# A fused attention and gated-expert layer: a head's normalisation on POOL, DVE's order and the transposes of y changed

**Profiler page.** One profiled execution on the slowest core, in us unless ns is written; L12 is line 12 of the kernel. 1 busy time (PEld: TensorE's weight loads), 2 busy tenths in 40 slices (PEclk: granted clock), 3 DMA queues, 4 the chain that ended last, 5 costly groups with the idle time before them and its releaser, 6 DMA issues.

```text
span 753.0 us, 11131 instructions
## 1 busy us (share of the span) xinstructions
PE 696.5 (92%) x3680; PEld 588.8 (78%) x3680; DVE 586.8 (78%) x1110; ACT 404.7 (54%) x1033; POOL 368.0 (49%) x325
## 2 busy tenths in 40 slices
PE   6796999999999999999999999999999999877697
PEld 5675878788888878788878787878888788666565
DVE  6768787979687798987886888887778889976532
ACT  3665556666555566565555666665565556532200
POOL 5545456363463656452555646362735552736400
PEclk8998999999999999999999999999999999999979
DMA  7112012111011011201011011111100101000011
GB/s 248 57 30 70 15 29 55 31 42 30 15 29 44 17 53 29 57 15 34 24 29 32 26 43 42 43 29 29 29 26 31 29 1 57 29 0 1 0 43 70
DMA packets 15608, 28.45 MB, mean 38 GB/s; under 512 B 1856, under 2 KB 2112, under 8 KB 15552
## 3 DMA queue, kind: packets, MB, share of 16 engines
q1 hardware_dynamic: 15552, 27.75, 12.6%
HBM read 25.64 MB, written 2.10 MB: 37 GB/s over the span
## 4 chain that ended last, share of the span: by engine, by line
PE 63%; DVE 21%; issue 7%; ACT 6%; POOL 2%; DMA 1%; SPq 0%; ACTq 0%; POOLq 0%
PE pj L353 9%; PE pj L355 9%; PE pj L354 9%; PE ob L353 5%; PE ob L354 5%; PE ob L355 5%; DVE probs L944 5%; DVE rope_sin L903 3%; PE tz L436 3%; DVE window L920 3%; PE pv L355 2%; PE pv L353 2%; PE pv L354 2%; DVE window L928 2%; DVE row_min L935 2%
## 5 line engine op out<-in xcount | busy, mean ns | idle before, releaser
L658 ACT ACTIVATE probs<-window,row_min 128x128 f32<-128x128 f32 x256 | 101.0, 395 | 172.2 <-DVE row_min L935 172.2
L353 PE MATMUL ob<-wo_hi,oT_hi 128*128 128x512 f32 x256 | 102.0, 398 | 1.6 <-DVE oT_lo L953 1.4
L353 PE MATMUL pj<-xT_hi,wq_hi 128*128 128x512 f32 x256 | 100.0, 391 | 1.1 <-DVE v_lo L894 0.6
L354 PE MATMUL ob<-wo_lo,oT_hi 128*128 128x512 f32 x256 | 100.6, 393 | 0.0
L355 PE MATMUL ob<-wo_hi,oT_lo 128*128 128x512 f32 x256 | 100.0, 391 | 0.0
L354 PE MATMUL pj<-xT_lo,wq_hi 128*128 128x512 f32 x256 | 99.8, 390 | 0.0
L355 PE MATMUL pj<-xT_hi,wq_lo 128*128 128x512 f32 x256 | 99.7, 390 | 0.0
L754 POOL TENSOR_TENSOR wo_lo<-raw,wo_hi 128x512 fp32r<-128x512 f32 x34 | 45.8, 1357 | 108.1 <-ACT wo_hi L589 108.1
L589 ACT ACTIVATE rope_sin<-pj 64x512 f32<-64x512 f32 x128 | 75.8, 592 | 35.4 <-PE pj L355 34.0
L944 DVE TENSOR_TENSOR probs<-probs,inv_sum 128x512 f32<-128x512 f32 x64 | 83.6, 1305 | 2.2
L795 POOL TENSOR_TENSOR own_hi<-zT_hi,own_keys 128x512 fp32r<-128x512 f32 x48 | 62.7, 1306 | 36.7 <-ACT zT_hi L589 36.7
(11 more groups left out here) (198 smaller groups left out, 1888.9 us busy)
## 6 DMA issues: line engine op xcount, KB each, us to landing
raw<-in_wq SPq DMA_DIRECT2D x32, 256.0 KB, 2.7
raw<-in_wo SPq DMA_DIRECT2D x32, 256.0 KB, 2.6
resid<-in_x SPq DMA_DIRECT2D x8, 256.0 KB, 5.2
raw<-in_wk SPq DMA_DIRECT2D x8, 256.0 KB, 2.7
raw<-in_wv SPq DMA_DIRECT2D x8, 256.0 KB, 2.5
layer_out<-probs SPq DMA_DIRECT2D x8, 256.0 KB, 2.0
raw<-in_w_base SPq DMA_DIRECT2D x4, 256.0 KB, 3.5
ag_sb<-in_a_gate SPq DMA_DIRECT2D x1, 274.0 KB, 5.2
```

What stands on the lines that cost most here:

```text
L353: nc.tensor.matmul(dst, lhs[0], rhs[0], start=start, stop=False)
L354: nc.tensor.matmul(dst, lhs[0], rhs[1], start=False, stop=False)
L658: last = nc.scalar.activation(probs[:, u % 2, i, j, :], window[:, i, :], ACT.Exp, bias=row_min[:, s % SMALL, i:i + 1], scale=-1.0, accum_o ...
```

**Timings so far.**

| what | value |
|---|---|
| median of three runs | 754.18 us |
| the profiled execution, its own time | 754.81 us |
| its span | 753.0 us |
| mean granted TensorE clock | 0.98 |
| PE busy | 696.5 us (92%) |
| DVE busy | 586.8 us (78%) |
| ACT busy | 404.7 us (54%) |
| POOL busy | 368.0 us (49%) |
| chain that ended last | PE 63%, DVE 21%, issue 7%, ACT 6% |

**Reference program.**

```python
x = x + attention(layernorm(x), wq, wk, wv, wo)
#   q, k rotated; scores masked to j <= i and j > i - 128
#   attn = softmax(scores); out = (attn @ v) @ wo
x = x + ffn(layernorm(x))
#   base = y @ W_base.T + b_base
#   gate = softmax(y @ W_gate.T), less a threshold, cut at 0, renormalised
#   moe = sum over experts of gate * ((y @ A.T) @ B) * 2
```

**Modification.** The product of a head's probabilities with its inverse sums moves from DVE to POOL, where it stands in the next slot, behind the rotary work of keys, v_diff and vd_low, and ahead of weight_low and own_parts. DVE keeps the inverse and takes it before q_low. On DVE take_own of the first pair comes before q_cos, zT_low behind the first minimum, and y_low ahead of the copies. On TensorE out_projection comes ahead of transpose_y.

```diff
@@ tensor
+                if s >= 5:
+                    out_projection(s - 5)
                 if SLOTS - 2 <= s < SLOTS + 4:
                     transpose_y(s - SLOTS + 2)
-                if s >= 5:
-                    out_projection(s - 5)
@@ gpsimd
+            def normalise(s):
+                u, j = unit_of(s), s % PER_GROUP
+                pool.wait_ge(inv_ready, s + 1)
+                e = probs[:, u % 2, :, j, :]
+                nc.gpsimd.tensor_tensor(e, e, inv_sum[:, s % SMALL, :].unsqueeze(2).to_broadcast([P, QB, P]), ALU.mult)\
+                    .then_inc(probs_ready, 1)
...
                     vd_low(group_of(unit_of(s - 4)) // 2 * 2 + batch_of(unit_of(s - 4)))
+                if 0 < s <= SLOTS:
+                    normalise(s - 1)
                 for at, _, _ in weights_at(s):
                     weight_low(at)
@@ vector
-            def normalise(s):
-                u, j = unit_of(s), s % PER_GROUP
+            def inverse(s):
                 dve.wait_ge(exp_done, 2 * s + 2)
                 nc.vector.reciprocal(inv_sum[:, s % SMALL, :], row_sum[:, s % SMALL, :]).then_inc(inv_ready, 1)
-                dve.wait_ge(inv_ready, s + 1)
-                e = probs[:, u % 2, :, j, :]
-                TT(e, e, inv_sum[:, s % SMALL, :].unsqueeze(2).to_broadcast([P, QB, P]), ALU.mult)\
-                    .then_inc(probs_ready, 1)
...
+                if SLOTS - 1 <= s:
+                    y_low(s - SLOTS + 1)
+                if s < SLOTS:
+                    take_own(s, 0)
                 if s + 1 < SLOTS:
                     q_cos(s + 1)
-                if s < SLOTS:
-                    take_own(s, 0)
-                if 4 <= s < SLOTS + 4:
-                    zT_low(s - 4)
-                if SLOTS - 1 <= s:
-                    y_low(s - SLOTS + 1)
                 if s < SLOTS:
                     take_before(s, 0)
                     take_own(s, 1)
                     lowest(s, 0)
+                if 4 <= s < SLOTS + 4:
+                    zT_low(s - 4)
+                if s < SLOTS:
                     take_before(s, 1)
...
+                if s < SLOTS:
+                    inverse(s)
                 if s + 1 < SLOTS:
                     q_low(s + 1)
-                if s < SLOTS:
-                    normalise(s)
```

**After the run.** New time over old: 1.0042, so close to no change.

The changed kernel takes 757.69 us (median of 15 runs, 754.61 to 760.12) where the kernel before takes 754.06 us (15 runs, 753.13 to 757.2): 1.0042 times as long, 95% interval 1.0027 to 1.0057. The profiled execution of the changed kernel took 755.82 us, with a span of 754.0 us, so it is one of the quicker ones: what the median has on top does not all show in it.

What follows compares the result with a forecast made beforehand. TensorE was taken to limit the long middle, and a ring of dependent steps each slot at the end. Terms 5.6 - 5.3 - 5.0 - 0.5 = -5.2 us took 754.2 to 749.0 us, range 742 to 757.

Steps and rivals of the forecast that it cites:

- vd_low stands in front of the product at seven boundaries: Every second boundary of four-head groups in the middle: vd_low precedes the product on POOL, charged 0.8 us each, +5.6 us.
- the other six boundaries lose their whole wait: Middle boundaries without vd_low ahead of the product: TensorE's wait for the normalised probabilities should vanish, 5.3 us less.
- The middle is a draw: Long middle stretch, bound by TensorE: +5.6 us at seven boundaries set against -5.3 us at the other six.
- the end gives 5.0 us: Last slots: the output projection, put ahead, covers the transposes' waits of 2.13, 1.46 and 1.46 us; 5.0 us go.
- 0.5 us more since DVE has less to do: Two last slots of scores, bound by DVE: each loses a 0.7 us product; 0.5 us kept, as POOL slows DVE.
- The strongest way to slower: Fourth slot: POOL's added 1.3 us per head stretches DVE's chain to the exponentials; 13 waits grow about 1 us, 762 us.

**Why the prediction was wrong.**

The forecast was 749 us, 5 us faster, in a range of 742 to 757; it became 757.7 us, just above that range and 3.6 us slower than before.

**The main cause.** The product that TensorE waits for was put on POOL behind vd_low, the low part of the values' differences, which is due in the same slot at every second boundary of units. POOL takes its instructions in order: with the inverse ready at 435.16 us it waited for vd_low's input until 436.1, ran vd_low for 1.82 us and started the product at 437.90. TensorE's wait there grew from 1.48 to 2.34 us. With only these two instructions of POOL exchanged, the kernel took 731.87 us, 25.8 us less than as changed and 22 us less than before the change. So with the product ahead of vd_low the whole change is a gain of 3%, and the product's place in POOL's order turned it into a loss.

**That vd_low stands in front of the product at seven boundaries, 0.8 us each: right.** It was read from POOL's order in the diff and from one vd_low in the trace. Measured 0.86 us each, 6.0 us in all. That the number fits so well is in part luck: vd_low started 0.4 us later in its slot than before (8.19 us behind the transposes of the slot ahead, where it was 7.78), and the product took POOL 1.04 us where 1.29 had been reckoned.

**That the other six boundaries lose their whole wait, 5.3 us: too much.** They keep 0.30 to 0.42 us, so 3.2 us went. The product did start sooner in its slot, by 0.74 us at three of them, as forecast, and by 0.46 at the others, but at all six it took 1.52 us beside a DVE product, where free it takes 1.04.

**"The middle is a draw": the step that failed.** The forecast set the seven longer waits against the six shorter ones, counted all of them at their length and took TensorE's clock as given. In the profiled executions the middle, from the transposes at the first boundary to those at the last one with vd_low, grew from 530.73 to 535.72 us: +6.0 and -3.2 us for the waits, 0.7 us in the slot behind the first boundary, and 1.45 us because the longer waits cost more than they last. After one wait of 2.33 us the granted clock fell from 1.00 to 0.50, and the slot behind it took 1.45 us more. This profile caught it once; the number changes from run to run, and the median has more of it. A variant with the same instructions in the middle (it differs in the order of the transposes of y) had it after four of the seven waits. With matmuls of no use put into the seven long waits, so that TensorE keeps working, the kernel took 753.2 us, 4.5 us less than as changed by the medians and 3.6 by the ratios to the kernel before, though the transposes behind the waits came no sooner by it. The mean granted clock was 0.980 over the ten runs with these matmuls and 0.974 over the fifteen of the changed kernel. Without these 4 us the whole change is a draw with the kernel before (0.9994 of its time, 0.9978 to 1.001) and still not the gain that was forecast: the waits cost what the end gives back. The Trainium skill, "TensorE: Matmul & The Clock Gate", section "What's actually happening", names two states of this clock, 1.2 GHz when the engine has idled and 2.4 GHz when it works; the rows of 0.50 and 1.00 agree.

**The first boundary was left out.** The forecast gave it no term. The first vd_low stands in front of the first group's product too; the wait of TensorE there rose from 6.50 to 7.88 us, and fell to 4.84 us with the two instructions exchanged. How much of it reached the time isn't clear: the same transposes started between 63.5 and 66.6 us in the profiled executions of the four kernels that have the wait of 7.9 us, and at 65.13 us before the change.

**That the end gives 5.0 us, since the output projection now covers the waits of y's transposes, and 0.5 us more since DVE has less to do: right, the size in part by luck.** It gave 5.4 us between the two profiled executions, and with only the order of these transposes put back the kernel took 764.72 us, 7.0 us more, of which their waits are 6.0. But the forecast counted three waits of 5.0 us where six, of 8.5 us, went, and it left out what came in their place: in the last slots TensorE's wait for the probabilities rose from 1.2 to 3.3 us, and 2.6 us of waits for own_lo, another product of POOL, are new.

**The strongest way to slower that the forecast named, that POOL's added work delays the exponentials and with them all 13 waits by 1 us, 762 us: the right side for another reason.** Six of the 13 waits became shorter. DVE's new order accounts for 0.4 us at the seven long ones: with DVE's order of before and the rest as changed the wait there was 1.93 us, and the time, 758.66 us, was not better; in its profile the clock fell after four of the seven waits, and the last slots were 3.4 us longer.

With the terms as measured, the sum is +6.0 - 3.2 - 5.4 and 3.6 to 4.5 for the clock, +1.0 to +1.9 us; with 1.4 us of the first boundary at most +3.3 us, against 3.6 measured. Of the 8.8 us between forecast and result the clock is the largest part (3.6 to 4.5), then the six short waits (2.1) and the first boundary (1.4 at most).

**What to carry to other kernels.**

When a product moves to an engine with idle time, read what stands in front of it in that engine's order in the one slot where somebody waits for it, and when the input of that instruction arrives; POOL's mean load of 49% before the change said nothing of this. An instruction with no reader soon belongs behind one that the limiting engine waits for. And a wait of TensorE is not priced by its length alone: look at the granted clock behind it.

**What the runs showed of the hardware.**

- The granted clock halved for some 3 us after waits of TensorE of 1.93, 2.13 and 2.33 us, but not after each of them: after one of seven waits of 2.33 us in one profile, after four of the same seven in another. Each time cost 1.4 to 1.6 us. After the seven waits of 1.48 us in the profiled execution before, it did not halve, nor after its wait of 2.13 us.
- A product of DVE with both inputs in SBUF waits for a POOL product that started first: beside POOL's product own_lo (431.71 to 433.00 us) DVE's sine product, started at 431.87, ended at 433.55 us; beside the product of the probabilities (417.80 to 418.84, with vd_low behind it) DVE's q_lo, started at 417.91, ended at 419.39 us. Both end 0.55 us behind POOL's end and take 1.68 and 1.48 us instead of 0.69. It holds the other way round too: POOL's product, started at 183.39 us, 0.07 us behind q_lo, ended 0.90 us behind it and took 1.52 us instead of 1.04. The Trainium skill, "SBUF — State Buffer", section "Who interferes with whom", says that a DVE instruction with two SBUF inputs contends with a GpSimd instruction that reads SBUF, and that the order of issue decides which one blocks; these rows agree.
- The product of the probabilities takes POOL 1.04 us when nothing is in its way (mean 1.10 us); the forecast had taken the 1.29 us of other POOL products of the same shape for it. On DVE it took 0.69 us free and up to 2.34 us beside POOL.
